# Gate and up by seven products of half size, h through memory, and a down projection that stays in PSUM

## What was changed

Gate and up are computed for both weight halves and both token halves at once. A 2 x 2 block product (gate and up by the two halves of the 1024 inputs, the two halves of the inputs by the two batches) needs eight block products; the form here takes seven, on sums of the blocks. The weight sums are made on GpSimd for each chunk, the seven factors of x once, in the Wo stage (five sums, and B11 and B22 themselves), and the products are combined in PSUM and SBUF. A half chunk `e` is one of two sets of 512 tokens of each batch.

```diff
+FACTOR = (0, 2, 1, 3, 6, 5, 4)
+BANK = (0, 1, 2, 0, 1, 3, 2)
+OPENS = (0, 1, 2, 5)
...
+            def product(e, j):
...
+                if b == 0:
+                    pe.wait_ge(w_lo, N_PROD * c + j + 1)
...
+                elif j == 3:
+                    pe.wait_ge(m2_ok, e + 1)
+                elif j == 4:
+                    pe.wait_ge(u_ok, e + 1)
...
+                for k in range(NC // 2):
+                    for a, x in ((0, 0), (0, 1), (1, 0)):
+                        last = nc.tensor.matmul(bank(e, j)[0:w, :], wc[c % 2][:, j, a, k, 0:w],
+                                                K.X[:, 4 * b:4 * b + 4, FACTOR[j], x, k, :],
...
+            def combine(c, q):
...
+                nc.gpsimd.tensor_tensor(wsum[:, q % 2, 0:n], wf[:, a, 0:n], wf[:, b, 0:n], op).then_inc(w_sum, 1)
+            def part_v(e):
...
+                nc.gpsimd.tensor_tensor(v[0:n, :], m1[0:n, :], u[0:n, :], ALU.add).then_inc(v_ok, 1)
+            def gated2(e):
...
+                nc.gpsimd.tensor_tensor(t[0:n, :], t[0:n, :], g2[0:n, :], ALU.mult).then_inc(h2_ok, 1)
```

```diff
+            def down_scaled(c):
+                n = width(c)
+                pool.wait_ge(d_sub, c + 1)
+                nc.gpsimd.tensor_tensor(dwf[0:n, c % 2, :], dwf[0:n, c % 2, :], dsz[0:n, c // 2 % 2, 0, :], ALU.mult)\
+                    .then_inc(d_mul, 1)
...
+            for c in range(3, CHUNKS):
+                if c + 1 < CHUNKS:
+                    down_shifted(c + 1)
+                if c + 2 < CHUNKS:
+                    down_unpack(c + 2)
+                down_low(c)
...
+            for pair in range(2):
+                for c in range(3):
+                    for i in (2 * pair, 2 * pair + 1):
+                        down(i, c)
+            for c in range(3, CHUNKS - 4):
+                for i in range(4):
+                    down(i, c)
+            for i in range(4):
+                for c in range(CHUNKS - 4, CHUNKS):
+                    down(i, c)
+            for i in range(4, NT):
+                for c in range(CHUNKS):
+                    down(i, c)
...
+            load_h(1, EARLY, CHUNKS, b_in[0][1])
+            sp.wait_ge(d_lo, CHUNKS)
+            load_h(1, 0, EARLY, b_in[0][0])
```

```diff
+                c = wo_chunk(g)
+                if c is not None:
+                    act.wait_ge(wo_in, 16)
+                    wait(act, wo_lo, c)
+                    nc.scalar.activation(K.wohl[:, c, 0, :], K.wo_raw[:, c, :], ACT.Copy, scale=K.sc[:, SO:SO + 1])\
+                        .then_inc(wo_hi, 1)
...
+            for i in range(NT):
+                normalise(i)
+                deviation(i)
+                if i > 0:
+                    copy_out(i - 1)
+                if i > 1 and i % 2 == 0:
+                    high(i // 2 - 1)
...
+            for p in range(NT // 2):
+                pool.wait_ge(zt_out, 2 * p + 2)
+                for out, a, b, op in ((S1, B11, B22, ALU.add), (S3, B12, B22, ALU.subtract), (S4, B21, B11, ALU.subtract),
+                                      (S6, B11, B12, ALU.add), (S7, B21, B22, ALU.add)):
+                    nc.gpsimd.tensor_tensor(sums[:, out, :], sums[:, a, :], sums[:, b, :], op).then_inc(sum_ok, 1)
+                if p < NT // 2 - 1:
+                    pool.wait_ge(hi_ok, 2 * p + 2)
+                    nc.gpsimd.tensor_tensor(x_of(p, S4, B21, 1), sums[:, S4:B21, :], x_of(p, S4, B21, 0), ALU.subtract)\
+                        .then_inc(lo_pool, 1)
```

More of the change, by code:

```diff
@@ L38 @@
 XS = 1024.0
+FS = 512.0
 QS = 2.0 ** -24
@@ L841, in _, with tile_at, x_of @@
+        def tile_at(i):
+            return i // 2 + i % 2 * UT
+        def x_of(p, first, last, x):
+            return K.X[:, p, first - 1:last - 1, x, :, :].rearrange("p m c q -> p m (c q)")
         @block.sync
         def _(sp):
[L843 to L855, removed]
+            def load(i):
+                wait(sp, x1_ok, i - 1)
+                sp.dma_start(xin[:, i % 2, :], xv[tile_at(i)]).then_inc(x_in[i % 2], 16)
+            load(0)
+            load(1)
+            for i in range(NT):
+                sp.wait_ge(x1_ok, i + 1)
+                sp.dma_start(x1v[tile_at(i)], x1[:, i % 2, :]).then_inc(x1_out[i % 2], 16)
+                if i + 2 < NT:
+                    load(i + 2)
@@ L859, in _ @@
         @block.scalar
         def _(act):
[L861 to L878, removed]
@@ L913, in _ @@
+            copy_out(NT - 1)
+            high(NT // 2 - 1)
         @block.vector
         def _(dve):
[L915 to L922 removed]
@@ L968, in _, with statistics @@
-            pair(dve, tile)
-            copy_out(NT - 1, 1)
-def phase_ffn(nc, K, gu_q, gu_sz, down_q, down_sz, x1_dram, out):
+            dve.wait_ge(const_ok, 3)
+            def statistics(i, j, src):
+                n = (2 * i + j) * 3
+                for h in range(2):
+                    nc.vector.bn_stats(st6[:, j, h, :], src[:, h * 512:(h + 1) * 512]).then_inc(stats, 1)
+                dve.wait_ge(stats, n + 2)
+                nc.vector.bn_aggr(mv[:, j, :], st6[:, j, :, :]).then_inc(stats, 1)
+                dve.wait_ge(stats, n + 3)
@@ new lines, in _ @@
+            for j in range(N_PROD):
+                high(0, j)
+            for e in range(N_E):
+                c, b = divmod(e, 2)
+                ahead = (lambda j: high(c + 1, j)) if b and c + 1 < CHUNKS else (lambda j: None)
+                last = e == N_E - 1
+                ahead(0)
+                ahead(1)
+                if last:
+                    down_high(0)
+                    down_high(1)
+                keep_m2(e)
+                ahead(2)
+                keep_m1(e)
+                ahead(3)
+                ahead(4)
+                gate2(e)
+                ahead(5)
+                if last:
+                    down_high(2)
+                gate1(e)
+                ahead(6)
+                high1(e)
+                high2(e)
```

990 lines of the change are left out of this document (606 added, 384 removed).

## The computation

```python
Wg, Wu, Wd = (dequantize(W_q, scale, zero) for the three)   # (nibble - zero) * scale
g = x @ Wg.T
u = x @ Wu.T
return (silu(g) * u) @ Wd.T
```

## The kernel as it stood

| what | value |
|---|---|
| runs | 2652.82 us median of 3 (2649.82 to 2653.9) |
| profiled execution | 2658.78 us, its span 2656.8 us |
| TensorE | 2443.0 us busy (92% of the span), mean granted clock 0.968 |
| VectorE | 1385.9 us (52%) |
| ScalarE | 755.8 us (28%) |
| GpSimd | 304.5 us (11%) |
| DMA | 147.81 MB, 56 GB/s in the mean |

### One profiled run, no edit

The page is one execution under the profiler, slowest core; times in us unless marked ns, Lnnn a source line. Parts: engine busy times, 40 slices in busy tenths (PEclk is TensorE's granted clock), DMA queues, the critical chain, the costliest instruction groups (busy, mean ns, idle before and its releaser), DMA issues.

```text
span 2656.8 us, 50441 instructions
## 1 busy us (share of the span) xinstructions
PE 2443.0 (92%) x21072; PEld 1328.5 (50%) x21072; DVE 1385.9 (52%) x2125; ACT 755.8 (28%) x1231; POOL 304.5 (11%) x242
## 2 busy tenths in 40 slices
PE   6599969999999969969999999999999999999994
PEld 3254537777777734434444444444444444444451
DVE  5444266666666617765535353535353535353538
ACT  2211106777777751212111111111112011201012
POOL 1432322222222220000000000000000000000005
PEclk9799969999999989989999999999999999999998
DMA  4322131121112112223202020303030303020107
GB/s 158 104 92 74 32 109 50 50 50 44 47 36 50 35 34 80 95 87 72 48 24 56 16 57 14 71 0 71 0 71 0 71 0 71 0 65 8 29 16 237
DMA packets 72262, 147.81 MB, mean 56 GB/s; under 512 B 14305, under 2 KB 37601, under 8 KB 69185
## 3 DMA queue, kind: packets, MB, share of 16 engines
q1 hardware_dynamic: 72096, 145.40, 19.7%
HBM read 117.32 MB, written 27.53 MB: 55 GB/s over the span
## 4 chain that ended last, share of the span: by engine, by line
PE 46%; DMA 3%; DVE 3%; issue 1%; SPq 1%; ACT 0%; POOLq 0%; POOL 0%; DVEq 0%
PE d_u L1155 17%; PE d_g L1155 17%; PE d_d L1166 12%; DMA d_gsz<-in_gu_sz 3%; DVE d_y L1250 1%; SPq L1041 1%; DVE d_wf L1207 0%; DVE d_st L1282 0%; DVE d_wf L1210 0%; DVE d_st L1288 0%; ACT d_sil L1101 0%; DVE d_nib L1197 0%; DMA d_gsz<-x_rows 0%; DVE d_mv L1295 0%; DVE d_wgu L1219 0%
## 5 line engine op out<-in xcount | busy, mean ns | idle before, releaser
L1166 PE MATMUL d_d<-d_wd,d_hT 128*128 128x512 f16 (+1 forms) x2112 | 472.4, 385 | 53.2 <-DVE d_y L1250 49.0
L1155 PE MATMUL d_g<-xT,d_wgu 128*128 128x512 f16 (+1 forms) x2112 | 487.0, 380 | 13.4 <-DVE d_wgu L1219 13.4
L1155 PE MATMUL d_u<-xT,d_wgu 128*128 128x512 f16 (+1 forms) x2112 | 484.6, 379 | 0.1
L738 DVE TENSOR_REDUCE b_mpart<-b_m 128x4 f32<-128x512 f32 x576 | 356.6, 685 | 185.9 <-PE b_m L634 185.8
L690 ACT ACTIVATE b_p<-b_st,k_score 128x512 f32<-128x512 f32 x576 | 348.7, 697 | 88.1 <-PE b_st L621 87.3
L1166 PEld LDWEIGHTS d_d<-d_wd,d_hT 128*128 128x128 f16 (+1 forms) x2112 | 206.5, 99 | 317.3 <-DVE d_y L1250 40.8
L1155 PEld LDWEIGHTS d_g<-xT,d_wgu 128*128 128x128 f16 (+1 forms) x2112 | 211.9, 100 | 259.4 <-DVE d_wgu L1219 13.7
L1234 DVE SCALAR_TENSOR_TENSOR d_h<-d_sil,k_h,d_u 128x512 f32<-128x512 f32 (+1 forms) x88 | 65.8, 747 | 517.6 <-ACT d_sil L1101 517.6
L1155 PEld LDWEIGHTS d_u<-xT,d_wgu 128*128 128x128 f16 (+1 forms) x2112 | 211.5, 100 | 245.0 <-DVE d_wgu L1219 0.6
L1250 DVE TENSOR_TENSOR d_y<-d_y,d_d 128x1024 f32<-128x1024 f32 x160 | 195.1, 1219 | 93.5 <-PE d_d L1166 89.8
L652 PE MATMUL b_av<-b_p,vals 128*32 128x128 f32 x4608 | 233.7, 275 | 0.0
(11 more groups left out here) (128 smaller groups left out, 1876.4 us busy)
## 6 DMA issues: line engine op xcount, KB each, us to landing
d_gsz<-in_gu_sz SPq DMA_DIRECT2D x80, 256.0 KB, 5.5
b_qst<-q_rows SPq DMA_DIRECT2D x48, 256.0 KB, 4.6
d_dsz<-in_down_sz SPq DMA_DIRECT2D x43, 256.0 KB, 10.1
d_gq<-in_gu_q SPq DMA_DIRECT2D x20, 512.0 KB, 3.8
a_xin<-in_x SPq DMA_DIRECT2D x16, 512.0 KB, 5.9
q_rows<-a_rhl SPq DMA_DIRECT2D x64, 128.0 KB
xT<-den_rows SPq DMA_DIRECT2D x64, 128.0 KB, 2.7
c_xin<-in_x SPq DMA_DIRECT2D x16, 512.0 KB, 4.0
```

The lines of the kernel that those rows point to most:

```text
L738: nc.vector.tensor_reduce(mpart[:, :, l, s - base(l)], M[G % M_RING][:].rearrange("p (h c) -> p h c", h=GQ), AX.X, ALU.max).then_inc(m_red, 1)
L1155: last = nc.tensor.matmul(out_bank[0:w, :], wgu[c][:, a, kc, m, 0:w], K.xT[:, x, kc, b * 512:(b + 1) * 512], start=(kc == 0 and a == x), s ...
L1166: last = nc.tensor.matmul(D[t % 2][:, h * 512:(h + 1) * 512], hT[0:w, a, c, t * P:(t + 1) * P], wd[0:w, b, c, h * 512:(h + 1) * 512], star ...
```

## A guess before measuring

TensorE was taken as busy nearly throughout the stages that matter. Feed-forward -170, Wo +41 and attention +1 gave -128 us: 2531 from the profiled 2658.78, and 2525 us after allowing 6.0 for the median; range 2478 to 2590.

## On the chip

Faster: a run takes 4.7% less time than it did.

The changed kernel takes 2527.43 us (median of 4 runs, 2526.62 to 2528.76) against 2653.36 us (4 runs of the kernel before beside it): a ratio of 0.9528, 95% interval 0.9514 to 0.9541, so 126 us or 4.7% less. The forecast was 2525 us.

What follows compares the result with a forecast made beforehand.

Steps and rivals of the forecast that it cites:

- Gate and up: Feed-forward products: 4224 matmuls become 3696 at 0.216 us, 114 us less, 798 us in all with no wait counted.
- fourth rival: Gate and up products: scattered moving operand is slower, 5% costing 40 us, 2565 us; chance 0.23 together with rival 2.
- The step on the room: Gate and up: path to the first product's copy leaves about 1 us per half chunk before the fourth product.
- Start: Feed-forward start: first product comes 7.4 us after the scales land instead of 3.07, so +4.3 us.
- Down: Down projection: waits for adds into `y` vanish, but late weight splitting at 5.65 us per chunk costs +18 us.
- Tail: Behind the last matmul: norm, scaling, add and last store take 8.9 instead of 18.6 us, 9.7 us less.
- Wo stage: Output projection after attention: making the factors of x lengthens it by 41 us, ending at 1227.6 instead of 1187.
- the circle: Wo stage: dependent steps across engines and in-order queues take 28 us per pair of tiles; TensorE's share is 22.7.
- Sum: Whole kernel: -170 feed-forward, +41 Wo stage and +1 attention make -128 us, forecast 2525 us.
- first rival: VectorE and GpSimd holding each other up costs little: Wo 23 and down 18 us less, 2484 us; chance 0.15.

Runs made afterwards that it cites:

- the four edits together: Changed kernel with down scaling on VectorE, down codes loaded before h, Wo-stage high and low parts later, one-operand norm bias: 2480.09 us.

## Looking back

### Why the prediction was right

**Gate and up: right.** 528 matmuls fewer at 0.216 us, -114 us and 44 x 7 x 2.59 = 798 us; seen are 800.2 us from the first product (1238.10) to the first down matmul (2038.32), its half clock included. The scattered operand costs nothing (fourth rival). The step on the room, "about 1 us", was mis-sized on the safe side: 2.5 and 3.9 us to the step that the end of the third product releases. ScalarE's steps follow each other at 0.53 to 0.62 us, not the 0.7 that I added up.

**Start: right.** Predicted 7.4 us from the scales to the first product, seen 7.5 (1230.59 to 1238.10; before, 3.07 from the first line of the earlier trace rows to the second).

**Down: mechanism right, sizes short.** Predicted 5.65 us per chunk and codes 22 us behind the last product; seen 5.52, and the unpacking that had waited for the codes at 2061.36, 23 us. The unpacking, a step with one operand, was counted among the steps that are held, though the earlier trace rows show only steps with two; the trace bears it out (2.87 us). But the scales came later still (2.58 us more of waiting), and VectorE waits 3.42 us for a high part ahead of its very last step, so the split ended at 117.5 us, not 113. And the last tiles, counted at full clock, ran slower behind waits of 4.04 and 1.95 us:

```profile
2148.67 5.30 PE L1239 MATMUL d_ps<-region,d_side 128*128 128x512 f16 x12 [4.04 <-DVE region L1467]
2155.91 34.37 PE L1239 MATMUL d_ps<-region,d_side 96*128 96x512 f16 x146 [1.95 <-DVE region L1467]
```

The first 12 take 5.30 us where 2.6 are usual, at a granted clock of 0.50. The first four tiles end at 137, not 132: +23 instead of +18. The sum had a slip as well: 113 + 1 + 3 x 5.18 is 129.5 and not 132, so by its own terms it was 8 us short and not 5. The 5.52 us do not decide whether GpSimd is held up too, as the prediction had it: the scaling starts 0.07 us behind the shift that it waits for, VectorE's next low part and shift stand behind the held unpacking, and nothing is left that could overlap. The second h block, which I had put at 127 to 134, caused no wait.

**Tail: right.** 8.9 predicted, 8.4 seen (2517.5 to 2525.9), in place of the 18.6 of the earlier trace rows.

**Wo stage: mechanism right, size 8 us too large.** With attention +42 predicted, +34 seen; the 1 us for attention did not show (its last matmul ends at 964.47, before at 966.49). The first product of the stage began at 981.35 (985.20 in the earlier trace rows), 2 us ahead of the forecast, and a pair takes 27.05 us instead of 28, 7 times. The terms of the circle, from sums to sums at 1132.79 and 1159.87: sums 6.17 (predicted 6.0), high 1.95 (2.1), GpSimd's low part to the end of the bias 4.16 (4.1), odd tile 6.69 (7.2), even tile 7.03 (7.4), copy 1.08 (1.05). The two norms were a few tenths too long each, since I took durations where the trace shows starts closer together. Behind the last transposes stand 15.0 us instead of 13.5: the five sums there take 7.66, not 6.0, as VectorE's low part meets them. The predicted wait of 5.3 us per pair came as 4.17 in one pair and 1.4 to 1.6 in the next. The pair is 0.95 us shorter than forecast, and behind each wait of 4.17 us TensorE loses 2.7 us at a lower clock (1.98 and 12.34 us instead of 1.11 and 10.52); these are the rest.

**Sum.** From the first to the last matmul of the feed-forward stage it is 1279.4 us (1238.10 to 2517.5) instead of 1438.5. Without the 114 us of the products, 45 us of waits went, where the prediction had 50. In all -128 predicted, -131 seen in the spans; the Wo stage is 8 us better and the feed-forward stage 5 us worse (-165 for -170). That the hit is closer than the steps were is luck. The first rival (no mutual hold, 2484 us) comes near the 2480 us of the four edits together, but it is no measure of the hold: the edits also move a load, and they move held steps rather than take the hold away.

The Trainium skill (SBUF — State Buffer, section "SBUF: two separate sides") says that VectorE and GpSimd take a shared pair of ports for a whole instruction, VectorE with two SBUF inputs or in its two-port modes. The runs agree for two inputs: beside GpSimd's low part the bias with two operands takes 3.58 us and with one 0.21. The one-operand `zn`, 0.81 us for 1024 columns, is held as well and takes 4.21; by that rule it would be in a two-port mode, which no run here shows by itself.

### What to carry to other kernels

Count the time of two engines that exclude each other as one queue: moving a step of 2.35 us from GpSimd back to VectorE (1.23 us) made the pair faster. In a loop that several engines share, write the circle down with each in-order queue and ask which step may stand later; moving two steps was worth 22 us. How much room a path has is best measured by lengthening it; in a trace, read it against a step that starts when the work ends that the path has to beat.

### What the runs showed of the hardware

- A step with one operand can be held as well: the unpacking of 1024 codes (0.68 us alone, 2.87 held) and `zn` (0.81, 4.21). A step of one column with one operand (0.21) is not.
- GpSimd is held up in turn. Its scaling of a chunk takes 2.33 to 2.36 us, but the last one, which starts 0.16 us into a low part of VectorE, takes 3.32: 1 us longer, and VectorE's step had 1.11 us left.

```profile
2149.88 1.27 DVE L1467 SCALAR_TENSOR_TENSOR region<-d_side,sc,region 96x1024 f16<-96x1024 f32 x1
2150.04 3.32 POOL L1603 TENSOR_TENSOR d_side<-d_side 96x1024 f32<-96x1024 f32 x1 [3.18 <-DVE d_side L1462]
```

- TensorE's clock falls in short waits. Behind a wait of 4.17 us the granted clock is 0.50 (1.2 of 2.4 GHz) from 1097.78 to 1103.00, so eight transposes take 1.98 us instead of 1.11 and the next 48 matmuls 12.34 instead of 10.52. In the changed kernel this cost no time in the Wo stage, as the circle sets the pair: 27.06 us with the longer wait and with the shorter one. In the run with `high` later it made every second pair 1.67 us longer, behind the same wait of 1.84 us, and in the down part it cost time as well.
